# A mixture-of-experts kernel: TensorE's weight places read step by step instead of sixteen every eight tiles

## What was changed

A parameter `count` lets the helper load one value. Each step then loads the gate/up place of tile t-1 just ahead of the waits of its gate/up products, and the down place of tile t-3 ahead of the waits of the activation's transpose. The loads of eight values ahead of the `finish` stages and at the top of each eight steps are gone. The products, their order and their waits stay.

```diff
-        def registers(engine, row, lag, t, top):
+        def registers(engine, row, lag, t, top, count=UN):
             return nc.values_load_multi_w_load_instructions(
-                reg_row[row:row + 1, lag, bass.ds(t.times(1), UN)], [engine], min_val=0, max_val=top,
+                reg_row[row:row + 1, lag, bass.ds(t.times(1), count)], [engine], min_val=0, max_val=top,
...
             pe.wait_ge(s_reg, 3)
-            offs = [registers(mybir.EngineType.PE, 1, 1, Tile(0, 0), (NE - 1) * GU),
-                    registers(mybir.EngineType.PE, 2, 3, Tile(0, 0), (NE - 1) * D)]
             finish(2, 0)
             finish(2, 1)
...
             def tiles(t, j):
-                if j is None or j < FT:
-                    if t.d % UN == 0 and j != 0:
-                        offs[0] = registers(mybir.EngineType.PE, 1, 1, t, (NE - 1) * GU)
-                        offs[1] = registers(mybir.EngineType.PE, 2, 3, t, (NE - 1) * D)
-                elif j == FT:
-                    offs[0] = registers(mybir.EngineType.PE, 1, 1, t, (NE - 1) * GU)
-                    offs[1] = registers(mybir.EngineType.PE, 2, 3, t, (NE - 1) * D)
...
                 if flive(j, 1):
                     u = t + (-1)
                     i = u.d % 2
+                    at = registers(mybir.EngineType.PE, 1, 1, t, (NE - 1) * GU, 1)[0]
                     pe.wait_ge(s_fh0, u.times(1, 1))
...
-                                  w_f[:, bass.ds(offs[0][t.d % UN] + (2 * GU + 2 * F * k), 2 * F)], start=(k == 0), stop=(k == KD - 1))
+                                  w_f[:, bass.ds(at + (2 * GU + 2 * F * k), 2 * F)], start=(k == 0), stop=(k == KD - 1))
                     last.then_inc(s_fg, 1)
+                if flive(j, 3):
+                    to = registers(mybir.EngineType.PE, 2, 3, t, (NE - 1) * D, 1)[0]
                 if flive(j, 2):
...
-                    mm(banks[BK_FY + i][:, 0:D], fat[:, i, :], w_f[:, bass.ds(offs[1][t.d % UN] + (DOWN0 + 2 * D), D)],
+                    mm(banks[BK_FY + i][:, 0:D], fat[:, i, :], w_f[:, bass.ds(to + (DOWN0 + 2 * D), D)],
```

## The computation

```python
topk_weight, topk_idx = _route(hidden, gate_weight, e_score_correction_bias)   # 4 of 16 experts
topk_weight = topk_weight / (topk_weight.sum(-1, keepdims=True) + 1e-20) * ROUTED_SCALE
weight_matrix = (one_hot(topk_idx, N_EXPERTS) * topk_weight[..., None]).sum(1)
g = jnp.einsum('th,nfh->ntf', hidden, gate_w)
u = jnp.einsum('th,nfh->ntf', hidden, up_w)
act = jax.nn.silu(g) * u
routed = jnp.einsum('ntf,nhf,tn->th', act, down_w, weight_matrix)
out = routed + _swiglu(hidden, sh_gate_w, sh_up_w, sh_down_w)
```

## The kernel as it stood

| | |
|---|---|
| time, median of 3 runs | 452.71 us (451.43 to 452.93) |
| time of the profiled execution | 451.23 us |
| its span, first to last instruction | 449.4 us |
| TensorE busy (matmul) | 365.7 us, 81% |
| VectorE, GpSimd, ScalarE busy | 59%, 53%, 51% |
| TensorE's share of the chain that ended last | 61% |
| "issue" in that chain | 8% |
| mean granted TensorE clock | 0.933 |

### Its profile

One profiled execution on the slowest core, in us unless ns is written; L12 is line 12 of the kernel. 1 busy time (PEld: TensorE's weight loads), 2 busy tenths in 40 slices (PEclk: granted clock), 3 DMA queues, 4 the chain that ended last, 5 costly groups with the idle time before them and its releaser, 6 DMA issues.

```text
span 449.4 us, 10429 instructions
## 1 busy us (share of the span) xinstructions
PE 365.7 (81%) x2750; PEld 269.6 (60%) x2751; DVE 265.0 (59%) x878; ACT 227.7 (51%) x580; POOL 237.5 (53%) x420
## 2 busy tenths in 40 slices
PE   1889899998899998869797689899999989999300
PEld 1776566665566665436575477778777877776200
DVE  3327866569877989652665424454444544453886
ACT  1133577776667675542732246566556655561100
POOL 1113124565357756877777317776768577773000
PEclk9999999999999999985888969999999999999655
DMA  8833520000012211222126734544455454502995
GB/s 264 310 134 106 173 62 20 22 23 29 13 42 74 76 59 60 89 93 79 69 104 217 234 102 139 163 150 133 134 153 160 126 155 148 161 12 72 311 340 210
DMA packets 35239, 56.44 MB, mean 126 GB/s; under 512 B 6969, under 2 KB 26240, under 8 KB 35200
## 3 DMA queue, kind: packets, MB, share of 16 engines
q1 hardware_dynamic: 28288, 38.13, 26.9%
q0 software_dynamic: 6912, 17.84, 11.0%
HBM read 32.36 MB, written 24.53 MB: 127 GB/s over the span
## 4 chain that ended last, share of the span: by engine, by line
PE 61%; DVE 12%; issue 8%; ACT 8%; POOL 5%; DMA 4%; SPq 1%; POOLq 0%; DVEq 0%; ACTq 0%
PE bank L1551 16%; PE bank L1567 8%; PE bank L1541 4%; PE bank L1257 4%; PE bank L1381 4%; PE bank L1297 3%; POOL tokens_by_expert L567 3%; ACT scratch L1117 3%; PE bank L1282 2%; DMA w_f<-results_by_token 2%; PE bank L1560 2%; DVE w_f L981 2%; PE bank L1305 2%; PE bank L1413 2%; ACT ot L1135 2%
## 5 line engine op out<-in xcount | busy, mean ns | idle before, releaser
L596 POOL DMA_INDIRECT results_by_token<-scratch,isel x80 | 78.6, 982 | 49.1 <-DVE scratch L973 27.3
L1167 ACT ACTIVATE qt<-bank,mod_cols 128x128 f32<-128x128 f32 x160 | 64.5, 454 | 52.3 <-PE bank L1541 52.1
L1551 PE MATMUL bank<-w_f,qt 128*128 x320 | 85.6, 391 | 1.2 <-ACT qt L1167 0.7
L567 POOL DMA_INDIRECT tokens_by_expert<-zrow,idx x64 | 63.6, 994 | 18.2 <-issue 16.5
L959 DVE TENSOR_TENSOR qt<-qt,bank 128x128 f32<-128x128 f32 x80 | 23.0, 288 | 78.2 <-ACT qt L1175 78.2
L1551 PEld LDWEIGHTS bank<-w_f,qt 128*128 128x128 f32 x320 | 55.9, 195 | 7.6 <-issue 2.2
L1567 PE MATMUL bank<-w_f,qt 128*128 x160 | 47.9, 382 | 0.0
L692 DVE TENSOR_REDUCE mx<-bank 128x4 f32<-128x512 f32 x64 | 39.7, 682 | 8.0 <-PE bank L1257 7.6
L535 POOL TENSOR_TENSOR qk_s<-scratch 128x320 f32<-128x320 f32 x16 | 14.4, 897 | 55.8 <-DVE scratch L875 55.7
L1541 PE MATMUL bank<-cf_s,xt 128*128 128x128 f32 x160 | 31.7, 282 | 10.1 <-issue 10.1
L508 POOL TENSOR_TENSOR pw_out<-pw_in,cf_s 128x3 f32<-128x3 f32 x21 | 18.8, 896 | 39.3 <-issue 19.0
(11 more groups left out here) (194 smaller groups left out, 739.7 us busy)
## 6 DMA issues: line engine op xcount, KB each, us to landing
xt<-tokens_by_expert SPq DMA_DIRECT2D x80, 144.0 KB, 2.2
w_f<-results_by_token SPq DMA_DIRECT2D x16, 512.0 KB, 5.3
w_f<-in_wbig SPq DMA_DIRECT2D x16, 432.0 KB, 5.2
tokens_by_expert<-zpad SPq DMA_DIRECT2D x17, 144.0 KB, 2.5
x_all<-in_x SPq DMA_DIRECT2D x16, 128.0 KB, 3.1
out<-x_all SPq DMA_DIRECT2D x16, 128.0 KB, 3.7
results_by_token<-scratch,isel POOLq DMA_INDIRECT x80
scratch<-in_wmod SPq DMA_DIRECT2D x2, 512.0 KB, 6.4
```

Of the source, the lines that this page charges most:

```text
L567: g.indirect_dma_start(out=z_dram, out_offset=bass.IndirectOffsetOnAxis(ap=idx[:, n, k:k + 1], axis=0), in_=zrow[:, n, :], in_offset=None) ...
L596: g.indirect_dma_start(out=y_dram, out_offset=bass.IndirectOffsetOnAxis(ap=isel[:, i:i + 1], axis=0), in_=fy[:, i % 4, :], in_offset=None, ...
L1167: a.activation(ht[:, i, k, :], banks[BK_FT + i][:, P * k:P * (k + 1)], ACT.Identity, bias=mod_cols[:, k:k + 1], scale=mod_cols[:, 2 + k:3 ...
L1551: last = mm(banks[BK_FG + i][:, 0:2 * F], ht[:, i, k, :], w_f[:, bass.ds(offs[0][t.d % UN] + (2 * GU + 2 * F * k), 2 * F)], start=(k == 0) ...
```

## Expected

The prediction took TensorE's array as the limit before the change and its instruction queue after it: 452.7 + 30 for eighty slower steps - 10 at the tops + 6 for fetching and placing = 479 us, between 455 and 500.

## Timing with the edit

The kernel now needs 2.2% more time.

The changed kernel took 461.67 us (461.09 to 463.79) against 452.23 us for the kernel before in the same runs: a ratio of 1.0218, interval 1.018 to 1.0256, so 9.4 us slower. The granted TensorE clock is 1.00 in both traces from 270 us to the end of the tile loop (in its first six us it is 0.52 before and 0.51 after).

A forecast was written before the change was run, and what follows sets the result against it.

The forecast's parts named there:

- the queue becomes the limit: TensorE's instruction queue in the tile loop: needs 1.9 to 2.1 us a step against 1.63 of matmuls, so it limits.
- a load of one value takes about 0.6 us: Two added register loads a step: each still one trip to SBUF, about 0.6 us, estimated from loads of eight.
- fetching and placing a value: Moments to fetch and place each loaded value in a step: 0.05 to 0.1 us a step, 4 to 8 us in all.
- the queue's other work: TensorE's queue apart from the loads, read at a top: 0.9 us with start-up, perhaps 0.7 to 0.9 in steady state.
- eighty steps pay: Tile loop: eighty steps at 2.0 us instead of 1.63 add 30 us.
- the tops give back up to 10 us: Top of every eight steps: the gap from two loads of eight goes, at most 10.1 us over ten places.
- The strongest way to the other side: Queue's other work under 0.4 us a step, or one-value loads much shorter: both loads hide, 444 us; faster 0.14.

## Review

### Why the direction was right and the size was not

**The main cause.** The changed kernel was forecast at 479 us, 26 us slower, and is 9.4 us slower (461.67 against 452.23) because TensorE's instruction queue, not its array, sets the pace of the tile loop. The array needs 1.63 us for a step of four tiles, the queue 1.87: 0.94 for waits, addresses and passing on the matmuls, and 0.92 for two loads of one register each. Shown in three ways: with the loads left in but reading from fixed addresses, without their address arithmetic, the step fell to about 1.66 us (median 1.68) and the kernel took 446.2; with one of the two loads put back to the top of every eight steps the step fell to 1.63 and the kernel took 448.4; with both loads moved together to the top of the step the kernel did not gain, 465.3. The last one also rules out that the loads hurt only by standing right ahead of the gate/up products.

**That the queue becomes the limit: right.** The prediction compared the queue's work in a step, put at 1.9 to 2.1 us, with the array's 1.63, and the sign came from that. The queue's work is 1.87: of the wrong terms in it, told next, one made it too large and another too small.

**That a load of one value takes about 0.6 us, as a load of eight does: wrong, and this is the step that failed.** It took 0.302 us in the median. The prediction had only loads of eight to read, and took their 0.6 us for the price of the trip. About half of it was the price of the eight values: (0.596 - 0.302) / 7 = 0.042 us for each further one. With two loads a step this term of the queue's work was 0.59 us too large, 42 us over 72 steps, more than the whole 30 us that the prediction added for the queue. With that price put back (eight values in each load, from the place that the kernel before uses) one execution of the kernel took 496.4 us, 46 us over the kernel before, although that run was spared most of the address arithmetic.

**That fetching and placing a value adds 0.05 to 0.1 us a step: too small.** The address instruction takes 0.104 us of the queue and the start of what follows the load 0.06, so 2 x 0.164 = 0.33 us a step. This error went the other way and hid part of the first. So the direction was in part luck: with 0.30 us for a load and its other terms as they stand (0.7 to 0.9 for other work, 0.05 to 0.1 for placing) the prediction's queue needs 1.35 to 1.6 us, which fits into 1.63, and its sum would have come out faster. What tipped the change to slower is the address arithmetic: with the loads at fixed addresses the kernel took 446.2 us, less than the 452.0 of the kernel before beside it.

**That the queue's other work is 0.7 to 0.9 us: nearly right.** It is 0.94. It was read at the top of a turn, where the queue had nothing to wait for, and that was the right place to read it: in an ordinary step of the kernel before, the queue fills the time with waits (0.40 us in the median ahead of the gate/up products alone).

**That eighty steps pay: eight too many.** The first eight are written out with constant addresses, and those of them that the loop's filling doesn't lengthen stayed at 1.63. So 72 x 0.24 = 17 us were paid.

**That the tops give back up to 10 us: about 6.** A turn lasted 14.45 us before, 1.4 more than eight steps of 1.63, and 15.69 after, 0.7 more than eight of 1.87. The prediction put the whole gap down to the two loads of eight. They are gone from the top, but the branch and its address arithmetic are queue time too, and a queue without a lead can't hide them: at one top after the change they take 0.48 us, and a load beside them takes 0.56 us instead of 0.30. Nine tops give 6 us; 17 - 6 = 11, and the loop is 10.8 us longer in the traces.

**The strongest way to the other side, that a load of one value is much shorter: half true.** The load was half as long, but what makes a load in a loop is the load, its address and the next instruction's start, 0.46 us, and twice that is more than the 0.69 us that the queue had to spare. Without the address arithmetic the kernel came near this rival's 444 us, at 446.2.

### What to carry to other kernels

Add up an engine's instruction queue as you add up its array: each control instruction of this queue (a wait, an address, a register operation) took about 0.1 us whatever its own 32 to 51 ns said, and work moved from a gap into the steps is free only as long as this sum stays under the array's time. A busy share can't show that limit; a hole that moves with the instruction that you move, weight loads that wait for "issue" once a step, and semaphore waits that have shrunk to their bare 51 ns, do. Price a small transfer by an instance of its own size, and split what the long one costs into the trip and the pieces before you multiply the trip by a hundred.

### What the runs showed of the hardware

- A register load's time depends on where its values begin. One value: 0.30 us in the median, at any place. Eight values from a multiple of eight: 0.59 to 0.60 us for most (48 of 160 took 0.62 to 0.85 where every load began there). Eight values from any other place: 1.93 to 2.21 us, which is 0.24 to 0.28 us a value. The Trainium skill ("Runtime: NRT & Kernel Launch", section "Instruction fetch mechanics") gives about 200 ns for each register of the register loads that it describes, even in bulk. The loads here read SBUF. Those that begin elsewhere come near that figure; eight from a multiple of eight, at 0.6 us in all, don't, and a further value costs 0.042 us there on average.
- With those long loads, in steps of 2.9 to 5.8 us with long holes in TensorE's work, the granted clock in the middle of the loop was 0.66, a mean between the levels 1.2 GHz (0.5) and 2.4 GHz (1.0). With loads of 0.6 us, in steps of mostly 2.2 to 2.5 us, it stayed at 1.00.
- Some loads of one value took 0.35 to 0.56 us, 13 of 160 in the changed kernel and 36 when the two stood side by side. 11 and 35 of these ran while SyncE issued the transfer of a tile, where 33 of 147 and 31 of 124 of the short ones did. That the issue is the cause is not shown.
